# Two attention layers: the value products of two neighbouring quads issued together

## The edit

`pv_quad` names the quads whose value products are issued at a place. It now names none at the places of even quads, and the waiting even quad and the odd one, in this order, at the places of odd quads. Even quads so run one quad later than before, odd quads where they did. The number of matmuls, their operands and everything on the other engines are as before.

```diff
         def pv_quad(n, q):
 
-            projected, attended, finished = batches(n)
-            if q < 2:
-                return [] if finished is None else [(finished, QUADS - 2 + q)]
-            return [] if attended is None else [(attended, q - 2)]
+            _, attended, finished = batches(n)
+            b, at = (finished, QUADS - 2 + q) if q < 2 else (attended, q - 2)
+            return [] if b is None or at % 2 == 0 else [(b, at - 1), (b, at)]
```

## What the kernel has to compute

```python
# layer 1: rotary q and k, normalised per head
attn = softmax(einsum('bthd,bshd->bhts', q, k) / sqrt(HD))
out  = einsum('bhts,bshd->bthd', attn, v)           # the value products
x    = layernorm(x + out @ Wo + bo)
# layer 2: no rotary, no norm of q and k
attn = softmax(einsum('bhnd,bhmd->bhnm', q, k) / sqrt(DK))
y    = einsum('bhnm,bhmd->bhnd', attn, v)           # the value products
x1   = x + y @ w_proj
x    = layernorm(x + (x1 + moe_mlp(layernorm(x1))))
```

## Baseline

| | |
|---|---|
| median of 3 executions | 1337.35 us |
| span of the profiled execution | 1339.3 us |
| TensorE matmul busy | 1253.0 us, 94% of the span |
| ScalarE busy | 922.2 us, 69% |
| VectorE busy | 795.5 us, 59% |
| busy in 200 to 600 us (layer 1) | PE 388.12, ACT 298.82, DVE 244.14 of 400 us |
| busy in 600 to 1000 us (layer 2) | PE 385.80, ACT 269.58, DVE 312.69 of 400 us |
| granted clock in these two | 1.00 and 0.99 |
| L531 over the whole span | 2048 records, 273.4 us busy |

### Profiler output for the unedited kernel

The page is one execution under the profiler, slowest core; times in us unless marked ns, Lnnn a source line. Parts: engine busy times, 40 slices in busy tenths (PEclk is TensorE's granted clock), DMA queues, the critical chain, the costliest instruction groups (busy, mean ns, idle before and its releaser), DMA issues. The chain is left out here.

```text
span 1339.3 us, 20871 instructions
## 1 busy us (share of the span) xinstructions
PE 1253.0 (94%) x7142; PEld 672.2 (50%) x7142; DVE 795.5 (59%) x1876; ACT 922.2 (69%) x1634; POOL 239.2 (18%) x182
## 2 busy tenths in 40 slices
PE   5699999999999999999999999999886899999996
PEld 2233343443443333343434443444234899999996
DVE  5235454554562778787878787878772554444442
ACT  1388788788787766676666676766653577777775
POOL 3212212212121000102020202011101122212211
PEclk8799999999999999999999999999998899999998
DMA  4254341331433122214131313122649121111110
GB/s 156 77 141 106 108 141 58 117 126 60 131 119 118 65 82 72 72 45 112 48 112 48 110 50 97 63 72 72 202 136 293 48 72 52 54 58 52 56 52 4
DMA packets 101086, 122.60 MB, mean 92 GB/s; under 512 B 7346, under 2 KB 86834, under 8 KB 100979
## 3 DMA queue, kind: packets, MB, share of 16 engines
q1 hardware_dynamic: 79302, 89.12, 21.6%
q10 hardware_dynamic: 17248, 19.27, 4.8%
q0 software_dynamic: 4432, 12.87, 3.2%
HBM read 46.89 MB, written 24.27 MB: 53 GB/s over the span
## 5 line engine op out<-in xcount | busy, mean ns | idle before, releaser
L757 ACT ACTIVATE w_space<-bank 128x512 f32<-128x512 f32 x1024 | 560.1, 607 | 262.8 <-PE bank L514 252.3
L973 DVE TENSOR_REDUCE negm<-bank 128x1 f32<-128x512 f32 x512 | 334.0, 684 | 102.3 <-PE bank L546 99.6
L514 PE MATMUL bank<-w_space 96*128 96x512 bf16 (+1 forms) x1024 | 354.0, 385 | 31.5 <-DMA w_space<-work_space 15.3
L531 PE MATMUL bank<-w_space 128*32 128x512 f32 x2048 | 273.4, 606 | 0.2 <-ACT w_space L766 0.2
L514 PEld LDWEIGHTS bank<-w_space 96*128 96x128 bf16 (+1 forms) x1024 | 93.5, 99 | 306.4 <-ACT w_space L757 214.7
L546 PE MATMUL bank<-w_space 96*128 96x512 bf16 x512 | 196.3, 383 | 8.7 <-DVE negm L973 2.4
L709 PE MATMUL bank<-w_space,work_space 128*128 x624 | 141.0, 379 | 0.0
L577 PE MATMUL bank<-work_space,wqkv_sb 128*128 128x512 f32 x256 | 125.0, 613 | 7.3 <-DMA wqkv_sb<-in_w_qkv_dram 6.2
L709 PEld LDWEIGHTS bank<-w_space,work_space 128*128 128x128 f32 x624 | 115.6, 190 | 14.1
L1407 POOL TENSOR_TENSOR work_space<-w_space,work_space 128x1024 bf16<-128x1024 f32 x32 | 68.2, 2133 | 297.3 <-ACT work_space L808 176.6
L1456 POOL DMA_INDIRECT out_dram<-o_space,work_space x39 | 57.6, 1477 | 206.2 <-DVE o_space L1340 194.6
(11 more groups left out here) (162 smaller groups left out, 1388.0 us busy)
## 6 DMA issues: line engine op xcount, KB each, us to landing
w_space<-work_space SPq DMA_DIRECT2D x372, 128.0 KB
w_space<-in_w_dram SPq DMA_DIRECT2D x14, 1024.0 KB
work_space<-rows_dram SPq DMA_DIRECT2D x39, 256.5 KB, 2.6
work_space<-in_x_t_dram ACTq DMA_DIRECT2D x8, 512.0 KB, 3.9
work_space<-in_x_dram ACTq DMA_DIRECT2D x8, 512.0 KB
x_dram<-xo SPq DMA_DIRECT2D x16, 256.0 KB, 4.2
h_dram<-row_sb SPq DMA_DIRECT2D x16, 256.0 KB, 2.1
work_space<-h_dram ACTq DMA_DIRECT2D x8, 512.0 KB, 3.9
```

What stands on the lines that cost most here:

```text
L514: nc.tensor.matmul(bank[:, :], k_stack[0:rows, b % 2, HEADS_AT_ONCE * g + j, kt * P:(kt + 1) * P], q_stack[0:rows, b % 2, HEADS_AT_ONCE * ...
L531: last = nc.tensor.matmul(pv_bank[VW * j:VW * (j + 1), :], v_aug[:, 1 - b % 2, at:at + VW], probs[:, q % PROBS, j, :], start=(kt == 0), st ...
L757: nc.scalar.activation(probs[:, q % PROBS, j, :], st_bank(b, c)[0][:, :], ACT.Exp, scale=SCALE).then_inc(exps, 1)
L973: ve.tensor_reduce(negm[:, c % TT, c // TT:c // TT + 1], mx_ring.bank(b, (g, c))[:, :], axis=AX.X, op=ALU.max, negate=True).then_inc(mx_ri ...
```

## Forecast, written ahead of the run

TensorE was taken to set the pace until about 1016 us. Of a 30 us ceiling, layer 1 was to keep about 11 us and layer 2 about 4: 15 us less, 1322 us, range 1305 to 1339.

## Measured

The edit cost 1.8% of the run time.

The changed kernel takes 1359.4 us (median of 4 runs, 1358.95 to 1361.54), the kernel before 1336.61 us beside it: a ratio of 1.018, 95% interval [1.0162, 1.0198]. That is about 24 us more where 15 us less was forecast.

What follows compares the result with a forecast made beforehand.

Steps and rivals of the forecast that it cites:

- until about 1016 us TensorE sets the pace: Both layers: TensorE, busy for 97% of layer 1's window and 96% of layer 2's, bounds the kernel until about 1016 us.
- the price of 1.10 us for every lone quad of products: TensorE, value products: a lone quad occupies 1.00 us plus 0.10 us of entry, so two separate quads cost 2.20 us.
- The saving itself: TensorE, value products: a pair costs 1.96 us instead of 2.20, 0.24 us less; 127 new pairs give a 30 us ceiling.
- Layer 1 was to keep 11 of the 15 us: Layer 1: ScalarE's three or four scores in hand, about 0.52 us each, almost bridge a pair; about 11 of 15 us kept.
- Layer 2 was to keep 4 of its 15 us: Layer 2: VectorE runs dry and TensorE waits in even quads, so about 4 of 15 us of saving are kept.
- VectorE would run dry in the longer blocks: Layer 2: at most two filled banks, 1.37 us of work, against 1.96 us without scores; VectorE dry for about 0.6 us.
- The rival: Layer 2: VectorE dry in every pair, never catching up; 51 us more, less 15 from layer 1, about 1373 us; slower 0.13.

## Afterwards

### Why the prediction was wrong

**The main cause.** In two quads of the stages of layer 2 (10 and 14), the value products had run inside a wait that VectorE (quad 14) and ScalarE (quad 10) set, and so had cost next to nothing. Moved behind the odd quad's products they cost 0.86 us each, and the wait stayed as long. In quad 14 TensorE takes 1.81 us from its last second-score matmul to the transposes of the negated maxima with about 1 us of products in between, and 1.81 us with nothing in between; in quad 10 of the same stage it is 1.46 and 1.46 us. With the two pairs to which these quads belong, of a batch's eight, undone in layer 2 the kernel took 1346.3 us instead of 1359.4 (ratio to the kernel before 1.0067 instead of 1.018): 15 of the 24 us lost. A steady stage became 1.7 us shorter, which over layer 2's eight stages makes 13.6 us; fewer stretches at half clock can be the rest, which is not shown. No run undid two other pairs.

**The step that failed: "until about 1016 us TensorE sets the pace".** From it followed the price of 1.10 us for every lone quad of products, so that each pair would save 0.24 us. In quads 10 and 14 VectorE and ScalarE set the pace, the lone quad had cost next to nothing, and its pair costs 0.86 us more than the odd quad alone. The step was taken from a busy share of 96 to 97%. That share does not separate work from waiting: a matmul's recorded 0.38 us against the 0.22 us that it occupies covers up to 0.16 us of wait behind each. With VectorE's row maximum cut from 0.684 to 0.423 us and nothing else touched, the kernel before fell to 1321.8 us (ratio 0.9884), which an engine that alone set the pace would not allow. The Trainium skill, "Perfetto Trace Analysis", Identifying the Most-Contended Engine, says that matmul busy time is not a good measure of how near TensorE is to its limit. This case's trace agrees: matmuls were recorded as busy for 96% of layer 2's window, and a lighter maximum on VectorE still brought 15 us.

**The saving itself was right.** The forecast was that two quads issued together occupy TensorE for 0.24 us less than two lone ones. A pair occupies 1.85 us (forecast 1.86), against 1.00 us for each lone quad, plus 0.10 us of entry each time, and the products' busy time fell from 273.4 to 250.8 us. The Trainium skill, "TensorEngine Tiling (Array Packing)", Key Properties, says that a change of tiling mode drains TensorE; this case's trace agrees, with 0.10 us on the way in and 1.00 - 0.86 = 0.14 us on the way out of the 32-column products.

**Layer 1 was to keep 11 of the 15 us that its pairs save, and kept none.** Its steady stages fell from 51.4 to 50.9 us, a quarter of the 1.9 that the saving allows. In part of the quads the exponentials run back to back, and there ScalarE seems to set the length; this is read from the trace, and no run made ScalarE's work lighter. ScalarE's timeline before:

```profile
318.92 2.08 ACT L757 ACTIVATE w_space<-bank 128x512 f32<-128x512 f32 x4
320.83 0.66 ACT L766 ACTIVATE w_space<-bank 128x512 f32<-128x512 f32 x1
321.31 2.14 ACT L757 ACTIVATE w_space<-bank 128x512 f32<-128x512 f32 x4
```

Four exponentials and a copy of a finished group, with no idle time: 321.31 - 318.92 = 2.39 us. The same place after:

```profile
316.18 2.07 ACT L756 ACTIVATE w_space<-bank 128x512 f32<-128x512 f32 x4
318.18 0.60 ACT L765 ACTIVATE w_space<-bank 128x512 f32<-128x512 f32 x1
318.67 2.06 ACT L756 ACTIVATE w_space<-bank 128x512 f32<-128x512 f32 x4
```

Again without idle time, 318.67 - 316.18 = 2.49 us: what TensorE saves there shortens nothing. The stage in which batch 7, the last of layer 1, is attended and the scores have three banks took 61.4 us instead of 58.0 with pairs in layer 1 alone. ScalarE has one score less in hand for the block there; no run gave a bank back, so this reading is argued, not shown. With pairs in layer 1 alone the kernel took 1341.8 us (ratio 1.0034), slower, if by little. Its stages balance to about zero, so about 4 us are in no stage of its trace and stay open.

**Layer 2 was to keep 4 of its 15 us and lost about 19.5** (24 us in all, 0.018 x 1337, less the 4.5 of layer 1's pairs, 0.0034 x 1337). The forecast saw that VectorE would run dry in the longer blocks and that TensorE would wait for it in the even quads, and took 11 us off for it, 0.17 us a pair. That size was nearly right for the six pairs outside quads 10 and 14: with only these six in layer 2, TensorE's waits ahead of second-score matmuls were 21.2 us instead of 13.2 in six stages, 8.0 / 36 = 0.22 us a pair. It eats their saving of 0.24; with what else was lost they cost 4.5 us together, and the other two 15. The rival, VectorE dry in every pair at 0.8 us each, had the engine right, but it spread evenly a loss that sits mostly in two quads a stage. With VectorE's maximum at 0.42 us, a steady stage of layer 2 took 67.7 us with pairs and 67.9 without, so what made it 2.2 us longer in the real kernel was VectorE's load: the added waits ahead of second-score matmuls went with it, while 1.5 us a stage ahead of the transposes stayed and took most of the 1.9 us saved.

**The shared bank was not the cause, only where the wait showed.** The transposes write a bank that VectorE must first have read for another purpose (the gate products). With all pairs kept and this bank read earlier, the transposes of quad 14 came 1.21 us behind the last second-score matmul instead of 1.81, and the kernel took 1363.2 us (ratio 1.0187), no better: the next matmuls waited for VectorE instead.

**The clock took a few microseconds more.** Windows of the changed kernel around 601 us and 677 us, the granted clock third from the end:

```profile
590.00:601.60 11.60, 10.31 (x68) 4.69 (x60) 8.19 (x17) 8.28 (x16) 0.00 (x0) 1.00 0.01 1
601.60:608.40 6.80, 6.53 (x29) 2.76 (x33) 4.55 (x17) 3.35 (x6) 0.00 (x0) 0.50 0.01 2
...
676.70:680.10 3.40, 3.40 (x14) 1.77 (x14) 2.00 (x6) 2.09 (x4) 0.00 (x0) 0.50 0.01 4
```

The share of 0.50 is the lower of the clock's two levels, 1.2 GHz. In both places TensorE had just waited 1.43 us ahead of the transposes in a quad 14. The same wait stands in the stages of batches 11 to 14 at the full clock, so the wait alone does not decide it. Batch 9's stage, which holds the dip of 6.8 us, took 74.4 us against 71.6 for its undisturbed neighbours, so it cost 2.8 us. The kernel before has the full clock from 62 to 960 us. The trace of the changed kernel has four such dips there, 17 us together, so they cost at most 8.5 us. One of them, 3.4 us long, falls into batch 7's stage: 63.0 us in the changed kernel against 61.4 with pairs in layer 1 alone, where the clock stayed full. The changed kernel's three other executions had a higher mean clock and were 2 us shorter.

### What to carry to other kernels

Before moving work on a busy engine, look for what it hides: measure from the instruction ahead of it to the one behind it, and ask what the later one waits for. If that end is set by another engine, the work is free where it stands and costs its full length where its own engine sets the pace, here 0.86 us against a saving of 0.24 us per pair. Batching by a fixed rule (every even piece waits for the next odd one) ignores this; where a switch costs 0.24 us, the pieces that stand in a wait of 1.5 to 1.8 us are the ones to leave alone.

### What was not expected of the hardware

- TensorE was recorded as 96% busy in layer 2, yet a lighter row maximum on VectorE alone brought 1.2% (1321.8 us).
- Halving the columns of VectorE's maximum over a bank brought it from 0.684 to 0.423 us only, so by these two sizes an estimated 0.16 us of it does not depend on the columns (2 x 0.423 - 0.684).
- The granted clock fell to 0.50 (1.2 GHz) behind a stretch with 89% busy time (10.31 of 11.60 us), right where TensorE had waited 1.43 us; score matmuls then stood 0.40 to 0.43 us apart instead of 0.22.
